# First attention, heads side by side: a batch spread over three steps, and v's remainder moved to VectorE

## The chip, the core and the metric

The kernel runs on one core of a Trainium2 chip. The metric is the time of one launch on the device, in microseconds. Five engines of the core take part: TensorE (PE) multiplies, and loads weights in a queue of its own (PEld); VectorE (DVE), ScalarE (ACT) and GpSimd (POOL) work elementwise; SyncE (SP) starts transfers. Each engine takes its instructions in order, and they wait for each other by semaphores.

## The reference

Two layers, each a gated cross attention and a gated feed-forward part, on 32 batches of 128 positions of 128 features. The change touches the first attention alone:

```python
x = x + tanh(g_xattn[0]) * L0_xattn(layernorm(x), ctx, ctx, w_q, w_k, w_v, w_o)
# L0_xattn: 16 heads of 64
q = (query @ w_q).reshape(B, Q, 16, 64).transpose(0, 2, 1, 3)      # k, v from ctx alike
scores = einsum('bhqd,bhkd->bhqk', q, k) * 64 ** -0.5
attn = softmax(scores, axis=-1)
out = einsum('bhqk,bhkd->bhqd', attn, v)
return out.transpose(0, 2, 1, 3).reshape(B, Q, 1024) @ w_o
```

After it come the first feed-forward part, the second attention and the mixture of experts.

## The kernel before

Four blocks of code run one after the other behind a preparation of weights. The first attention is one of them, lines 592 to 1030. It handles one batch (a tile of 128 x 128) after another; `step(b, ...)` of each engine is the order in which that engine works, written out by hand. PE, DVE and ACT run step 0, then a loop `Fori(0, QUADS)` of seven rounds with four steps in each, then steps 29 to 31, so the loop goes back six times. POOL's loop has two steps in a round.

Precision: every fp32 operand of a matmul is split in two fp16 parts, a high part (ACT rounds the result from its PSUM bank into SBUF) and a remainder (bank minus high part). `product` (L115 to L117) issues three matmuls: high x high, high x low, low x high.

One batch goes through these stages:
- `normalize` (DVE, L748), `turn` (PE, L870 and L871: x and context are transposed into bank 0), `hi_turned` (ACT) and `lo_turned` (DVE, L754).
- `project` (PE) in six units, q0, k0, v0, q1, k1, v1, each of 512 columns (8 heads). They use two banks in turn, `PROJ`, by the parity of the numbers in `UNITS`. `hi_qk` (ACT, L672) and `lo_qk` (DVE, L767) split q and k. For v, `keep_v` (ACT) writes the high part (L679) and then a whole fp32 copy `v32` in SBUF (L682), with which the bank is free; POOL's `lo_v` (L637) subtracts, since POOL doesn't read PSUM.
- `rough` (PE, L911: scores of the high parts), `maxima` (DVE, L772), `turn_peak` (PE, L918) and `keep_peak` (DVE, L760) give each row's offset for the softmax.
- `scores` (PE, L928 and L933) for 8 heads at a time, over both halves of the rows of the array; `exps` (ACT, L689 and L690: exponential in fp32 and in fp16), `group` (POOL, L632: remainder `prob_lo`). A quarter is 4 heads; each of four quarters has its exps and group.
- `times_v` (PE) per quarter, whose 65th column is the row's sum; `norm` (DVE, L779 reciprocal and L782 product), `turn_o` (PE, L957 and L958), `hi_o` (ACT, L696) and `lo_o` (DVE, L790).
- `output` (PE, into bank 7), `residual` (DVE, L796), `statistics` (DVE, L801) and POOL's `layer_norm`.

In step b before, PE works on the scores of batch b, on the last two quarters of batch b-1 and its output, and projects batch b+1; so a batch's attention lies over two steps. The first product of batch b's quarters 0 and 1 comes in the step of its scores.

Of the kernel before, what the change touches and what calls it, by code (L numbers as in the profile page):

```python
# [27 lines left out]
ALU = mybir.AluOpType  # L28
# [3 lines left out]
P = 128  # L32
# [13 lines left out]
def gated_layers(nc, x, ctx, mask, g_xattn, g_ffn, wq0, wk0, wv0, wo0, w_r, w_k, w_v, mu_r, mu_k,  # L46
# [3 lines left out]
    with ExitStack() as whole:  # L50
# [483 lines left out]
        with ExitStack() as att:  # L534
# [7 lines left out]
            v32 = a_sb("v32", [P, 2, 8 * D0])  # L542
# [42 lines left out]
            UNITS = {"q0": 0, "k0": 1, "v0": 2, "q1": 3, "k1": 4, "v1": 5}  # L585
# [31 lines left out]
            @block.gpsimd  # L617
            def _(pool):
                pool.memset(peak[:, :], 0.0).then_inc(blanks_ready, 1)
                pool.memset(v_s[:, :, 0, :, D0:D0 + 1], 1.0).then_inc(blanks_ready, 1)  # L620
                pool.memset(v_s[:, :, 1, :, D0:D0 + 1], 0.0).then_inc(blanks_ready, 1)
                pool.memset(q_slots[:, :, :, :, :, :], 0.0).then_inc(c_blank, 1)
                pool.memset(k_groups[:, :, :, :, :], 0.0).then_inc(c_blank, 1)
                pool.memset(v1[:, :, :, 0, :, D1:D1 + 1], 1.0).then_inc(c_blank, 1)
                pool.memset(v1[:, :, :, 1, :, D1:D1 + 1], 0.0).then_inc(c_blank, 1)
                pool.memset(peak_rows[:, :, :], 0.0).then_inc(c_blank, 1)

                def group(n, par):
# [5 lines left out]
                def lo_v(a, par, j):  # L634
                    pool.wait_ge(v_kept, 2 * a + j + 1)
                    hs = slice(8 * j, 8 * j + 8)
                    pool.tensor_tensor(v_s[:, par, 1, hs, 0:D0], v32[:, j, :].rearrange("p (h d) -> p h d", d=D0),  # L637
                                       v_s[:, par, 0, hs, 0:D0], ALU.subtract).then_inc(v_lo, 1)
# [10 lines left out]
                lo_v(0, 0, 0)  # L649
                step(0, 0)  # L650
                with pool.Fori(0, B // 2 - 1) as i:
                    for j in range(2):
                        step(2 * i + 1 + j, 1 - j)
                        wait_beside(pool, stat_done, 2 * i + 1 + j)
                        layer_norm(pool, 1, 2 * i + j, 2 * i + j, 1)
                step(B - 1, 1, after=False)
                for b in (B - 2, B - 1):
                    pool.wait_ge(stat_done, b + 1)
                    layer_norm(pool, 1, b, b, 1)

            @block.scalar
            def _(act):
# [36 lines left out]
                def step(b, par, kept=0, first=False, after=2):  # L699

                    a, ap = b + 1, 1 - par
                    exps(b, 0)
                    if not first:
                        hi_o(b - 1, 2)
                    if after >= 1:
                        hi_qk(a, ap, "q0")
                        hi_qk(a, ap, "k0")
                    exps(b, 1)
# [4 lines left out]
                    exps(b, 2)  # L713
                    if after >= 2:
                        hi_turned(b + 2, par, kept)
                    exps(b, 3)
                    if after >= 1:
                        hi_qk(a, ap, "q1")
                        hi_qk(a, ap, "k1")
                    hi_o(b, 0)  # L720
                    if after >= 1:
                        keep_v(a, ap, 1)
                    hi_o(b, 1)
# [4 lines left out]
                act.wait_ge(blanks_ready, 3)  # L728
                keep_v(0, 0, 0)
# [3 lines left out]
                keep_v(0, 0, 1)  # L733
# [4 lines left out]
                step(B - 3, 1, 16 * (B // 2 - 1))  # L738
                step(B - 2, 0, after=1)
                step(B - 1, 1, after=0)  # L740
                hi_o(B - 1, 2)
                hi_o(B - 1, 3)

            @block.vector
            def _(dve):
# [16 lines left out]
                def lo_qk(a, par, name):  # L762
# [5 lines left out]
                                      to[:, par, 0, cs, :].rearrange("p c q -> p (c q)"), ALU.subtract).then_inc(qk_lo, 1)  # L768

# [33 lines left out]
                def step(b, par, first=False, after=2):  # L803
                    a, ap = b + 1, 1 - par
                    if after >= 2:
                        normalize(b + 2)
                    if not first:
                        norm(b - 1, 3)
                        lo_o(b - 1, 2)
                    if after >= 1:  # L810
                        lo_qk(a, ap, "q0")
                        lo_qk(a, ap, "k0")
                        maxima(a, 0, 0)
                        maxima(a, 0, 1)
                    if not first:
                        lo_o(b - 1, 3)
                    norm(b, 0)
                    norm(b, 1)
                    if after >= 2:
                        lo_turned(b + 2, par)  # L820
                    if not first:
                        residual(b - 1)
                        statistics(b - 1)
                    if after >= 1:
                        lo_qk(a, ap, "q1")
                        lo_qk(a, ap, "k1")
                    lo_o(b, 0)
# [3 lines left out]
                    norm(b, 2)  # L831
                    if after >= 1:
                        keep_peak(a, ap)
                    lo_o(b, 1)
# [7 lines left out]
                maxima(0, 0, 0)  # L842
                maxima(0, 0, 1)
                lo_qk(0, 0, "q1")
                lo_qk(0, 0, "k1")
                lo_turned(1, 1)
                maxima(0, 1, 0)
                maxima(0, 1, 1)
                keep_peak(0, 0)
# [4 lines left out]
                step(B - 3, 1)  # L854
                step(B - 2, 0, after=1)
                step(B - 1, 1, after=0)
                norm(B - 1, 3)
                lo_o(B - 1, 2)
                lo_o(B - 1, 3)
                residual(B - 1)  # L860
                statistics(B - 1)

            @block.tensor
            def _(pe):
# [8 lines left out]
                def project(a, par, name):  # L873
# [3 lines left out]
                    if name == "q0":  # L877
                        pe.wait_ge(turn_lo, a + 1)
                        ahead(pe, qk_lo, 4 * a)
                    elif name == "k0":  # L880
                        ahead(pe, v_kept, 2 * a)
                    elif name == "v0":
                        pe.wait_ge(qk_lo, 4 * a + 1)
                    elif name == "q1":
                        pe.wait_ge(qk_lo, 4 * a + 2)
                    elif name == "k1":
                        pe.wait_ge(v_kept, 2 * a + 1)
                    else:
                        pe.wait_ge(qk_lo, 4 * a + 3)
# [77 lines left out]
                def step(b, par, ctx_count=0, first=False, after=2):  # L967
                    a, ap = b + 1, 1 - par
                    scores(b, par, 0)
                    if not first:  # L970
                        turn_o(b - 1, 2)
                        times_v(b - 1, ap, 3)
# [3 lines left out]
                    if not first:  # L976
                        turn_o(b - 1, 3)
                    if after >= 1:
                        project(a, ap, "v0")
                        rough(a, ap, 0, 0)  # L980
                    times_v(b, par, 0)
                    scores(b, par, 1)
                    if after >= 2:
                        turn(b + 2, par, ctx_count)
                    times_v(b, par, 1)
                    if not first:
                        output(b - 1)
                    if after >= 1:
                        project(a, ap, "q1")
                        project(a, ap, "k1")  # L990
                    turn_o(b, 0)
                    if after >= 1:
                        rough(a, ap, 1, b + 3 if after >= 2 else B)
                        project(a, ap, "v1")
                    turn_o(b, 1)
                    times_v(b, par, 2)
# [6 lines left out]
                project(0, 0, "v0")  # L1003
# [3 lines left out]
                turn(1, 1, 16)  # L1007
                project(0, 0, "v1")
                rough(0, 0, 1, 2)
# [6 lines left out]
                step(B - 3, 1, 16 * (B // 2))  # L1016
                step(B - 2, 0, after=1)
                step(B - 1, 1, after=0)
                turn_o(B - 1, 2)
                times_v(B - 1, 1, 3)  # L1020
                turn_o(B - 1, 3)
                output(B - 1)
# [1075 lines left out]
```

## Time and profile before

| | us |
|---|---|
| median of 3 runs (1151.45 to 1153.13) | 1151.92 |
| the profiled execution | 1154.26 |
| span of the profiled execution | 1152.5 |
| first attention, from the first transposed input to the last residual | 57.7 to 558.8 |

Busy shares over the whole span: PE 82%, PEld 57%, DVE 68%, ACT 59%, POOL 57%. They are means over stages with different limits. Times in the rows are from the start of the span. A row of a timeline gives start, duration, engine, line, operation, what is written from what is read, shape and count, and in brackets for how long the engine stood idle before and who released it. On DVE and ACT the next instruction can start before the end of the one ahead of it; ends of matmuls are modelled, their starts aren't.

### The profile page before, as it was taken

What the parts mean: (1) busy time and instruction counts of PE and PEld (TensorE: products, weight loads), DVE (VectorE), ACT (ScalarE), POOL (GpSimd) and SP (SyncE); (2) the same over time, 40 slices, a digit from 0 to 9 for tenths busy, and PEclk for the clock granted to TensorE, in tenths of its full rate; (3) what the DMA queues carried; (4) which work ended last, traced back from release to release, by engine and by line L of the source; (5) the groups of instructions that cost most, each with busy time, mean ns of one, the idle gap of its engine ahead of it and who ended that gap; (6) DMA issues with size and microseconds to landing.
All of it is one profiled execution on the core that took longest, in us unless ns stands there. A gap on an engine that the chain in (4) does not pass through costs nothing. (4 is left out here: it accounts for less than half of the span.)

```text
span 1152.5 us, 36599 instructions
## 1 busy us (share of the span) xinstructions
PE 947.2 (82%) x13140; PEld 655.4 (57%) x13185; DVE 780.5 (68%) x1951; ACT 685.1 (59%) x1339; POOL 652.6 (57%) x938
## 2 busy tenths in 40 slices
PE   0478788787878787888674998999958999999997
PEld 0456566665666665666451554555535666666665
DVE  5767667575757575776373786788646777777775
ACT  2257667565756565776261775677645666666654
POOL 3556556564656464666253676778863555555554
PEclk9889999998989898999695999999978999999999
DMA  7610000000000000000000000000000000000000
GB/s 192 166 31 12 12 11 11 10 11 9 11 12 11 10 11 10 11 9 5 1 1 14 15 21 21 6 16 26 6 2 1 11 11 2 9 9 9 9 10 11
DMA packets 36915, 22.10 MB, mean 19 GB/s; under 512 B 20470, under 2 KB 32300, under 8 KB 36780
## 3 DMA queue, kind: packets, MB, share of 16 engines
q1 hardware_dynamic: 35116, 18.85, 6.3%
q8 instruction: 110, 1.80, 0.6%
q10 hardware_dynamic: 1664, 1.25, 0.4%
q14 instruction: 25, 0.20, 0.1%
HBM read 12.74 MB, written 2.10 MB: 13 GB/s over the span
## 5 line engine op out<-in xcount | busy, mean ns | idle before, releaser
L632 POOL TENSOR_TENSOR prob_lo<-prob,prob_hi 128x512 f16<-128x512 f32 x128 | 148.3, 1159 | 158.4 <-ACT prob_hi L690 124.4
L1814 POOL TENSOR_TENSOR g_s<-g,g_s 128x512 f16<-128x512 f32 x128 | 145.5, 1158 | 140.9 <-ACT g_s L1847 140.9
L1360 POOL TENSOR_TENSOR pr_lo<-pr,pr_hi 128x512 f16<-128x512 f32 x128 | 144.2, 1159 | 75.0 <-ACT pr_hi L1427 75.0
L689 ACT ACTIVATE prob<-bank 128x512 f32<-128x512 f32 x128 | 76.4, 596 | 95.8 <-PE bank L933 93.3
L1946 DVE SCALAR_TENSOR_TENSOR g<-bank,cols,silu 128x512 f32<-128x512 f32 x128 | 94.0, 748 | 42.0 <-ACT silu L1840 22.8
L1840 ACT ACTIVATE silu<-bank,cols 128x512 f32<-128x512 f32 x128 | 86.8, 684 | 59.3 <-PE bank L117 58.4
L1426 ACT ACTIVATE pr<-bank 128x512 f32<-128x512 f32 x128 | 80.1, 626 | 40.3 <-PE bank L1648 40.3
L1847 ACT ACTIVATE g_s<-g 128x512 f16<-128x512 f32 x128 | 79.8, 628 | 33.1 <-DVE g L1946 21.3
L115 PE MATMUL bank<-zT,up 128*128 128x512 f16 x256 | 97.8, 382 | 0.0
L116 PE MATMUL bank<-zT,up 128*128 128x512 f16 x256 | 97.8, 382 | 0.0
L117 PE MATMUL bank<-zT,up 128*128 128x512 f16 x256 | 97.6, 381 | 0.0
L772 DVE TENSOR_REDUCE peak<-bank 128x4 bf16<-128x512 f32 x128 | 82.2, 684 | 17.1 <-PE bank L911 16.9
L115 PE MATMUL bank<-down,g_s 128*128 128x128 f16 x512 | 89.2, 219 | 4.5 <-POOL g_s L1814 4.5
L1956 DVE SCALAR_TENSOR_TENSOR acc<-bank,gate,acc 128x128 f32<-128x128 f32 x256 | 72.0, 344 | 27.1 <-PE bank L117 26.5
L928 PE MATMUL bank<-queries,keys 64*128 64x128 f16 x1536 | 71.4, 224 | 21.8 <-issue 21.6
L117 PE MATMUL bank<-down,g_s 128*128 128x128 f16 x512 | 89.0, 219 | 0.0
L116 PE MATMUL bank<-down,g_s 128*128 128x128 f16 x512 | 89.0, 219 | 0.0
L1503 DVE TENSOR_REDUCE peak_rows<-bank 128x4 bf16<-128x512 f32 x128 | 82.9, 689 | 3.8 <-PE bank L1622 3.8
L637 POOL TENSOR_TENSOR v_s<-v,v_s 128x512 f16<-128x512 f32 x64 | 72.0, 1125 | 18.1 <-ACT v L682 15.2
L779 DVE RECIPROCAL inv<-bank 128x4 f32<-128x4 f32 x128 | 22.8, 178 | 86.6 <-PE bank L117 86.6
L1427 ACT ACTIVATE pr_hi<-bank 128x512 f16<-128x512 f32 x128 | 81.1, 634 | 0.0
L115 PE MATMUL bank<-v_s,prob_hi 128*128 128x65 f16 x512 | 62.0, 197 | 18.4 <-DVE o_s L782 18.4
(293 smaller groups left out, 3432.4 us busy)
## 6 DMA issues: line engine op xcount, KB each, us to landing
ctx_in<-ctx SPq DMA_DIRECT2D x32, 64.0 KB, 1.8
ctxT<-xcT SPq DMA_DIRECT2D x32, 64.0 KB, 2.0
q_slots<-q_all SPq DMA_DIRECT2D x32, 64.0 KB, 1.9
x_out<-acc SPq DMA_DIRECT2D x8, 256.0 KB, 2.3
w_s<-L_ffn_W SPq DMA_DIRECT2D x1, 1024.0 KB, 10.1
k_groups<-k_all SPq DMA_DIRECT2D x32, 32.0 KB, 1.9
wq_s<-L_xattn_w_q SPq DMA_DIRECT2D x1, 512.0 KB, 4.2
wk_s<-L_xattn_w_k SPq DMA_DIRECT2D x1, 512.0 KB, 5.3
```

Source lines behind the costliest of these rows:

```text
L115: pe.matmul(to, left[0], right[0], start=start, stop=False)
L116: pe.matmul(to, left[0], right[1], start=False, stop=False)
L117: return pe.matmul(to, left[1], right[0], start=False, stop=stop)
L632: pool.tensor_tensor(prob_lo[:, par, :], prob[:, par, :], prob_hi[:, par, :], ALU.subtract).then_inc(problo_done, 1)
L772: dve.tensor_reduce(peak[:, D0 * i + 4 * r:D0 * i + 4 * r + 4], ROUGH[i][:, :].rearrange("p (h k) -> p h k", k=P), AX.X, ALU.max).then_inc ...
L1360: pool.tensor_tensor(pr_lo[:, g, :], pr[:, g, :], pr_hi[:, g, :], ALU.subtract).then_inc(c_lo, 1)
L1426: act.activation(pr[:, g, :], SCORE1[g][:, :], ACT.Exp, scale=float(D1) ** -0.5)
L1427: act.activation(pr_hi[:, g, :], SCORE1[g][:, :], ACT.Exp, scale=float(D1) ** -0.5)\
L1503: dve.tensor_reduce(peak_rows[:, :, i], ROUGH1[i % 2][:, :].rearrange("p (g k) -> p g k", k=P), AX.X, ALU.max).then_inc(c_max, 1)
L1814: pool.tensor_tensor(g_s[:, e % 2, c, 1, :], g32[:, c, :], g_s[:, e % 2, c, 0, :], ALU.subtract).then_inc(g_lo, 1)
L1840: act.activation(silu[:, c, :], H1B[c][:, :], ACT.Silu, bias=b1_col[:, C * e + c:C * e + c + 1]).then_inc(silu_done, 1)
L1946: dve.scalar_tensor_tensor(out=g32[:, c, :], in0=H3B[c][:, :], scalar=b3_col[:, C * e + c:C * e + c + 1], in1=silu[:, c, :], op0=ALU.add, ...
```

## The change

- `UNITS` becomes q0, k0, q1, k1, v0, v1: the order of the six projections. v0 still goes to the first bank of `PROJ`, v1 to the second.
- `keep_v` writes the high part of v only. `v32` is gone. `lo_v` is DVE's and subtracts straight from the PSUM bank; so the bank is free for the next projection (q0, k0 of the batch behind) when DVE's `lo_v` is done, where it was free after ACT's copy.
- All engines' steps are in a new order. Step b holds: projections and rough scores of batch b+1, scores of batch b and its first two products with v, the last two products, all four turns and the output of batch b-1, the turn of batch b+2. A batch lies over three steps; there is a 33rd step for the tail.
- `normalize` works three batches ahead, not two.

```diff
-            UNITS = {"q0": 0, "k0": 1, "v0": 2, "q1": 3, "k1": 4, "v1": 5}
+            UNITS = {"q0": 0, "k0": 1, "q1": 2, "k1": 3, "v0": 4, "v1": 5}
 # POOL
-                def step(b, par, after=True):
-                    lo_v(b, par, 1)
+                def step(b, first=False):
+                    if not first:
+                        group(G * b - 2, 0)
+                        group(G * b - 1, 1)
                     group(G * b, 0)
                     group(G * b + 1, 1)
-                    if after:
-                        lo_v(b + 1, 1 - par, 0)
-                    group(G * b + 2, 0)
-                    group(G * b + 3, 1)
 # ACT, keep_v
-                                   PROJ[u % 2][:, :].rearrange("p (h d) -> p h d", d=D0), ACT.Copy)
-                    ahead(act, v_lo, 2 * a + j - 1)
-                    act.activation(v32[:, j, :], PROJ[u % 2][:, :], ACT.Copy).then_inc(v_kept, 1)
+                                   PROJ[u % 2][:, :].rearrange("p (h d) -> p h d", d=D0), ACT.Copy).then_inc(v_kept, 1)
 # DVE
+                def lo_v(a, par, j):
+                    dve.wait_ge(v_kept, 2 * a + j + 1)
+                    hs = slice(8 * j, 8 * j + 8)
+                    dve.tensor_tensor(v_s[:, par, 1, hs, 0:D0],
+                                      PROJ[j][:, :].rearrange("p (h d) -> p h d", d=D0),
+                                      v_s[:, par, 0, hs, 0:D0], ALU.subtract).then_inc(v_lo, 1)
 # PE, project
                     if name == "q0":
                         pe.wait_ge(turn_lo, a + 1)
-                        ahead(pe, qk_lo, 4 * a)
+                        ahead(pe, v_lo, 2 * a - 1)
                     elif name == "k0":
-                        ahead(pe, v_kept, 2 * a)
+                        ahead(pe, v_lo, 2 * a)
...
+                        pe.wait_ge(qk_lo, 4 * a + u - 1)
```

The new orders of a full step, with a = b + 1:

```
PE    project q0 k0 (a) | turn_o 0, times_v 2 (b-1) | scores 0 (b) | rough 0 (a) | turn_o 1 (b-1)
      project q1 (a) | times_v 3 (b-1) | project k1 (a) | turn_o 2 (b-1) | turn (b+2) | times_v 0 (b)
      scores 1 (b) | turn_o 3 (b-1) | project v0, rough 1, project v1 (a) | times_v 1 (b)
      output (b-1) | turn_peak (a)
ACT   keep_v 1 (b) | exps 2, 3 (b-1) | hi q0 (a) | hi_o 0 (b-1) | hi k0 (a) | exps 0 (b) | hi_o 1 (b-1)
      hi q1 (a) | exps 1 (b) | hi_o 2 (b-1) | hi_turned (b+2) | hi k1 (a) | hi_o 3 (b-1) | keep_v 0 (a)
DVE   lo q0 (a) | lo_o 0, norm 2 (b-1) | lo k0, maxima 0/0 (a) | lo_o 1, norm 3 (b-1) | maxima 0/1, lo q1 (a)
      lo_o 2 (b-1) | lo_turned (b+2) | lo k1 (a) | norm 0 (b) | lo_o 3 (b-1) | maxima 1/0, 1/1, lo_v 0, lo_v 1 (a)
      norm 1 (b) | residual (b-1) | normalize (b+3) | keep_peak (a) | statistics (b-1)
POOL  group 2, 3 (b-1) | group 0, 1 (b) | layer_norm of an earlier batch
```

## Rows read from the trace of the kernel before

**Rows 1.** Busy time by window (start:end, length, each engine): an ordinary step, a step back.
```profile
234.79:249.00 14.21, 12.24 (x221) 9.40 (x217) 10.27 (x27) 9.98 (x21) 8.95 (x17) 1.00 0.04 10
...
263.21:283.35 20.14, 14.99 (x223) 11.61 (x223) 10.21 (x26) 10.07 (x21) 8.93 (x17) 0.83 0.04 10
```

**Rows 2.** Waits from 100 to 520 us: engine, line, releaser, total us, times, longest.
```profile
DVE inv L779 <- PE bank L117: 75.5, 54, 6.0
...
PE bank L928 <- issue: 21.6, 6, 3.9
```

**Rows 3.** Timeline of PE in ordinary steps: the first matmul of each block.
```profile
232.13 0.40 PE L911 MATMUL bank<-keys,queries 64*128 64x128 f16 x8 [0.46 <-ACT keys L672]
232.46 0.39 PE L115 MATMUL bank<-v,xcT 128*128 128x512 f16 x1
...
233.28 0.30 PE L957 MATMUL bank<-ident,o_s 128*128 128x128 f32 x1
...
233.52 0.19 PE L115 MATMUL bank<-v_s,prob_hi 128*128 128x65 f16 x1
...
239.93 0.20 PE L115 MATMUL bank<-v_s,prob_hi 128*128 128x65 f16 x1
...
240.40 0.34 PE L928 MATMUL bank<-queries,keys 64*128 64x128 f16 x6
...
241.40 0.33 PE L870 MATMUL bank<-ident,xn 128*128 128x128 f32 x1
...
242.44 0.19 PE L115 MATMUL bank<-v_s,prob_hi 128*128 128x65 f16 x1 [0.60 <-DVE o_s L782]
...
242.81 0.22 PE L115 MATMUL bank<-o,oT 128*128 128x128 f16 x1
...
244.14 0.22 PE L115 MATMUL bank<-xcT,q 128*128 128x128 f16 x1
...
244.81 0.22 PE L115 MATMUL bank<-xcT,k 128*128 128x128 f16 x1
```

**Rows 4.** Timeline of DVE in the same step, in stretches without waits.
```profile
246.31 0.69 DVE L767 TENSOR_TENSOR keys<-bank,keys 128x512 f16<-128x512 f32 x1
246.92 0.41 DVE L790 TENSOR_TENSOR oT<-bank,oT 128x256 f16<-128x256 f32 x1
247.25 1.28 DVE L772 TENSOR_REDUCE peak<-bank 128x4 bf16<-128x512 f32 x2
248.45 0.17 DVE L779 RECIPROCAL inv<-bank 128x4 f32<-128x4 f32 x1
248.66 0.42 DVE L782 TENSOR_TENSOR o_s<-bank,inv 128x256 f32<-128x256 f32 x1
249.00 0.28 DVE L760 CAST peakT<-bank 128x128 bf16<-128x128 f32 x1
249.19 0.41 DVE L790 TENSOR_TENSOR oT<-bank,oT 128x256 f16<-128x256 f32 x1
```

**Rows 5.** Timelines of ACT and POOL: from an exponential pair to its remainder, and one copy.
```profile
241.64 0.60 ACT L689 ACTIVATE prob<-bank 128x512 f32<-128x512 f32 x1 [0.66 <-PE bank L933]
242.13 0.59 ACT L690 ACTIVATE prob_hi<-bank 128x512 f16<-128x512 f32 x1
...
242.80 1.16 POOL L632 TENSOR_TENSOR prob_lo<-prob,prob_hi 128x512 f16<-128x512 f32 x1 [0.63 <-ACT prob_hi L690]
...
245.68 0.60 ACT L672 ACTIVATE keys<-bank 128x512 f16<-128x512 f32 x1
```

**Rows 6.** Where the loop goes back: PE's timeline, and the window behind it (clock third from last).
```profile
143.07 0.50 PE L928 MATMUL bank<-queries,keys 64*128 64x128 f16 x6 [3.54 <-issue]
...
143.00:147.90 4.90, 4.83 (x64) 4.60 (x65) 0.94 (x3) 1.71 (x4) 1.16 (x1) 0.50 0.01 3
```

**Rows 7.** Two lines of code: count, duration in ns, first and last start in us.
```profile
L760 DVE CAST peakT<-bank x32: 279/281/291, 69.1 to 540.7; 128x128 bf16<-128x128 f32 x32
...
L796 DVE TENSOR_TENSOR xs<-bank,xs x32: 291/292/293, 92.5 to 558.5; 128x128 f32 x28, 128x128 f32<-128x128 f32 x4
```

More of the change, by code:

```diff
@@ L732, in _ @@
                 hi_turned(1, 1)
-                keep_v(0, 0, 1)
+                act.wait_ge(blanks_ready, 3)
+                keep_v(0, 0, 0)
                 step(0, 0, 16, first=True)
@@ L830, in step @@
                         maxima(a, 1, 1)
-                    norm(b, 2)
+                        lo_v(a, ap, 0)
+                        lo_v(a, ap, 1)
+                    if after >= 0:
+                        norm(b, 1)
+                    if not first:
+                        residual(b - 1)
+                    if after >= 3:
+                        normalize(b + 3)
                     if after >= 1:
                         keep_peak(a, ap)
-                    lo_o(b, 1)
+                    if not first:
+                        statistics(b - 1)
                 normalize(0)
@@ L842, in _ @@
                 maxima(0, 0, 0)
+                lo_qk(0, 0, "q1")
                 maxima(0, 0, 1)
-                lo_qk(0, 0, "q1")
+                lo_turned(1, 1)
                 lo_qk(0, 0, "k1")
-                lo_turned(1, 1)
+                normalize(2)
                 maxima(0, 1, 0)
                 maxima(0, 1, 1)
+                lo_v(0, 0, 0)
+                lo_v(0, 0, 1)
                 keep_peak(0, 0)
@@ L853, in _ @@
                         step(4 * i + j, j % 2)
-                step(B - 3, 1)
+                step(B - 3, 1, after=2)
                 step(B - 2, 0, after=1)
                 step(B - 1, 1, after=0)
[L857 to L861, printed above, removed]
+                step(B, 0, after=-1)
             @block.tensor
@@ L965, in output, with step @@
                     last.then_inc(out_done, 1)
-                def step(b, par, ctx_count=0, first=False, after=2):
+                def step(b, par, ctx_count=0, first=False, after=3):
                     a, ap = b + 1, 1 - par
[L969 to L972, printed above, removed]
                     if after >= 1:
@@ L976, in step @@
                     if not first:
+                        turn_o(b - 1, 0)
+                        times_v(b - 1, ap, 2)
+                    if after >= 0:
+                        scores(b, par, 0)
+                    if after >= 1:
+                        rough(a, ap, 0, 0)
+                    if not first:
+                        turn_o(b - 1, 1)
+                    if after >= 1:
+                        project(a, ap, "q1")
+                    if not first:
+                        times_v(b - 1, ap, 3)
+                    if after >= 1:
+                        project(a, ap, "k1")
+                    if not first:
+                        turn_o(b - 1, 2)
+                    if after >= 2:
+                        turn(b + 2, par, ctx_count)
+                    if after >= 0:
+                        times_v(b, par, 0)
+                        scores(b, par, 1)
+                    if not first:
                         turn_o(b - 1, 3)
@@ L979, in step @@
                         project(a, ap, "v0")
[L980 to L985, printed above, removed]
+                        rough(a, ap, 1, b + 3 if after >= 2 else B)
+                        project(a, ap, "v1")
+                    if after >= 0:
+                        times_v(b, par, 1)
                     if not first:
                         output(b - 1)
[L988 to L996, printed above, removed]
                     if after >= 1:
@@ L1007, in _ @@
                 turn(1, 1, 16)
+                project(0, 0, "v0")
+                rough(0, 0, 1, 2)
                 project(0, 0, "v1")
-                rough(0, 0, 1, 2)
                 turn_peak(0)
@@ L1015, in _ @@
                         step(4 * i + j, j % 2, 32 * i + 16 * (j // 2) + 32)
-                step(B - 3, 1, 16 * (B // 2))
+                step(B - 3, 1, 16 * (B // 2), after=2)
                 step(B - 2, 0, after=1)
                 step(B - 1, 1, after=0)
[L1019 to L1022, printed above, removed]
+                step(B, 0, after=-1)
         with ExitStack() as ffn:
```

104 lines of the change are left out of this document (48 added, 56 removed).

## The prediction

> **What bounds the kernel now.** I first asked where in the span the changed stage lies. The start of the copy of the peaks (L760), once per batch, marks the batches: batch 0 at 69.1 us, batch 31 at 540.7, and the stage's last residual follows at 558.5 [rows 7]. Everything after that is untouched. Next, the busy time of one ordinary step of 14.21 us [rows 1]: PE 12.24, DVE 10.27, ACT 9.98, POOL 8.95, at full TensorE clock. No engine is full, so the step is bound by waits. The list of waits names them: above all DVE's reciprocal for the product with v (75.5 us in 54 waits) [rows 2]. That is one batch's own chain: scores, exponential, POOL's remainder, product, normalization, turn, copies. Two quarters of a batch run nearly end to end, with too little of the next batch in between. A second kind of step costs more: where the loop of four steps goes back (six times), a step takes some 20 us [rows 1]. There PE waits 3.54 us for nothing that the profile shows, and then runs at a granted 0.50, the lower of its two levels (1.2 GHz) [rows 6]; six such waits sum to 21.6 us [rows 2].
>
> So the question is what a step costs once the chain is laid over three steps: then the fullest engine should set it, and I lay that step out.
>
> **VectorE's work in the new step.** What counts is the distance from one start to the next with nothing waited for [rows 4]: a remainder of q or k 0.61, a remainder of o 0.33, a pair of maxima 1.20 (0.60 each), a normalization 0.55, the peaks' copy 0.20. Not in the rows, so estimated from these by size: remainder of the turned input 0.33 (as o's, same 256 elements), residual and statistics 0.22 each (as the peaks' copy, 128 elements), the input's normalization 0.30 (above the copy, below o's remainder). New are two remainders of v of 512 elements from PSUM. Lower bound 0.60 (maxima, 512 elements), upper 0.69, the whole duration of q's and k's remainder with the same operand types; the strided destination could push it to the top, so I take 0.64. Two of the four normalizations wait for a turn as well, for which I add 0.08 each. Sum: 4x0.61 + 4x0.60 + 4x0.55 + 0.16 + 4x0.33 + 0.33 + 2x0.64 + 0.44 + 0.30 + 0.20 = 11.07 us.
>
> **TensorE's work.** By the starts of neighbouring blocks [rows 3]: projection of q or k 0.67 (four), of v 0.82 (two), rough scores 0.33 (two), turn of o 0.24 (four), product with v 0.37, or 0.47 where scores follow (two each), scores 1.00 and 0.90 (the second with no change of row height behind it, my estimate), output 1.33, turn of x and context 0.28 and of the peaks 0.12 (estimates from a turn of o and one small matmul). Sum 11.2 us. Nothing is added here.
>
> **ACT and POOL** lose work: two copies of v in fp32 a step, at 0.49 as for any 512 elements [rows 5], and POOL two remainders. Off the bound, these are worth nothing by themselves. POOL's loss frees nothing but delay: no remainder of v stands in front of prob's any more.
>
> **Do the waits fit?** Put 0 at the start of project(q0). With the lengths above, PE's blocks start at: q0 0, k0 0.67, turn 1.33, product 1.58, scores 2.05, rough 2.95, turn 3.28, q1 3.53, product 4.20, k1 4.57, turn 5.24, turn of x 5.49, product 5.87, scores 6.34, turn 7.38, v0 7.63, rough 8.45, v1 8.78, product 9.60, output 9.97, peaks 11.30; end 11.42. ACT's copy of q0 can start 0.87 after the projection does (244.81 to 245.68), lasts 0.60, and DVE starts 0.03 behind it, at 246.31 in the rows [rows 3 to 5]: 1.50. So DVE: lo_q0 1.50, lo_o 2.18, norm 2.51, lo_k0 3.06, maxima 3.67, lo_o 4.68, norm 5.01, maxima 5.64, lo_q1 6.24, lo_o 6.85, lo_turned 7.18, lo_k1 7.51, norm 8.12, lo_o 8.75, maxima 9.08, lo_v 10.28 and 10.92, norm 11.56, residual 12.11, normalize 12.33, the peaks' copy 12.63, statistics 12.83; end 13.05. That is 11.55 after its start, so the step is 11.55. Two waits are in it: 0.07 for the first turn's copy, and 0.41 at the second lo_o. There the block of scores ends at 2.95, the exponential starts 0.24 to 0.35 behind (block over at 241.40, exponential at 241.64 [rows 3, 5]), and hi_o, which lo_o needs, stands behind that exponential on ACT.
>
> What is late next? Project(q0) and (k0) now stand behind lo_v on DVE, and with them all of PE's queue, ACT's copies and DVE's next step. They are released at 11.1 and 11.7 and wanted at 11.55 and 12.2: a cover of 0.4 to 0.5, and once it is gone each 0.1 us of delay is 0.1 us a step. ACT's keep_v of the second half starts at 9.6, well before DVE reaches lo_v at 10.92. The next scores want the peaks' copy, done at 12.9 and wanted at 13.6. An exponential pair takes 0.49 + 0.59 to its end, POOL starts 0.08 later and takes 1.16 [rows 5]; each of the four remainders is done 0.1 to 0.4 before PE reaches its product. normalize(b+3) writes the one buffer that turn(b+2) has read at 5.8. SP's loads and copies of the context follow the turns, a step early as before. PE's 11.2 is the lower bound of a step.
>
> **The step back of the loop** stays: the body has the same matmuls and seven rounds. It costs now 5.3 us a time on average (31 steps: 540.7 - 69.1 = 471.6, less 31x14.21, is 31 over six). After it PE runs at half clock [rows 6]. There, waits on other engines now hide a part; with PE nearly full, less is hidden. I take 6.0, with 5.3 and 8 as bounds (3.6 of waiting, and 4.9 us at half clock cost 2.4).
>
> **Front and tail.** Batch 0: v0 now comes after q1 and k1, both remainders of v and a third input stand before the peaks' copy; I place it at 69.5 instead of 69.1. Step 0 has no older batch; by the same layout its interval is 12.1. In the tail, counted from the last peaks' copy, scores are over at 1.6, POOL's first two remainders at 4.3 and 5.5, the second scores at 5.7, the last two remainders at 8.4 and 9.6, the last product at 10.2, its normalization, turn and both copies at 12.5, output and residual at 14.2. I take 14.5, since TensorE may be at half clock with so little to do; now it is 558.5 - 540.7 = 17.8 [rows 7].
>
> **Sum.** 69.5 + 12.1 + 30x11.55 + 6x6.0 + 14.5 = 478.6, against 558.5: 79.9 us less. The profiled execution (span 1152.5, time 1154.26) would come to 1074.4; it lies 2.3 above the median of the runs, 1151.92, so the forecast is 1072.0.
>
> **Rivals.**
> - *DVE needs its full durations.* Does an instruction of DVE start before the one ahead of it has ended? The rows say so: keys' remainder, 246.31 + 0.69 = 247.00, and the next starts at 246.92 [rows 4]. If in the new mixture, with more waits between them, this overlap went, DVE would need 4x0.69 + 4x0.64 + 4x0.63 + 4x0.41 + 0.41 + 2x0.69 + 0.29 + 0.36 + 0.28 + 0.29 = 12.5, with 0.5 of waits 13.0 a step: 1.45x30 = 43 us more, 1116. Any other loss of 1 to 2 us a step (the covers of 0.1 to 0.5 above are thin) comes out here too. [...]
> - *Slower: the waits move with the work.* DVE now idles 14.21 - 10.27 = 3.94 a step [rows 1]. Its queue is in a fixed order, and the two remainders of v, now in it, hold the banks that q0 and k0 of the next batch are projected into: a ring from project(q0) over ACT and the whole of DVE's queue back to project(q0). If the ring keeps DVE's idle time of before, a step is 10.27 + 1.38 + 3.94 = 15.6, and 69.5 + 12.1 + 30x15.6 + 32 + 14.5 = 596, 38 slower: 1190. It decides once DVE idles over 2.6 us a step. Against it: the layout finds 0.5, since 75.5 us over some 27 steps, 2.8 of the 3.94, are waits for the product [rows 2], and in the new order a whole other batch's work stands between scores and product.
> - *Nothing gained*: the two cancel at 14.2 us a step, about 1150.
>
> **How the numbers follow.** Forecast (up to 12.2 us a step) 0.64; full durations or a like loss 0.28; slower 0.06; no change 0.02. The likeliest case alone spans 1059 (PE's 11.2 and 5.3 at the step back) to 1092. The range runs from 1059 up into the first rival, to 1112. About 0.2%, 2.3 us, can be told from no change: faster 0.92, same 0.02, slower 0.06.
>
> **What will show it.** Right: peaks' copies 11.4 to 11.8 us apart, DVE idle under 1 us a step, no wait of over 0.2 at project(q0) and (k0), remainders of v at 0.6 to 0.7 us, six long steps 5.3 to 8 us longer than the others, the last residual near 479 us. Wrong: DVE's starts apart by whole durations (first rival); PE waiting for lo_v at each step's start (the ring); or PE waiting for "issue" outside the six places, since no stretch of the trace of before runs its matmuls as densely for a whole step.

## The result and the profile after

| | before | forecast | after |
|---|---|---|---|
| median of the runs | 1152.53 | 1072.0 | 1055.19 (1054.22 to 1057.65) |
| span of the profiled execution | 1152.5 | | 1054.3 |
| first peaks' copy | 69.1 | 69.5 | 71.8 |
| first interval of the peaks' copies | | 12.1 | 10.86 |
| ordinary step | 14.21 | 11.55 | 11.16 (mean of 24) |
| a step back, above that | 5.3 (mean) | 6.0 | 3.9 (mean of six) |
| last peaks' copy to last residual | 17.8 | 14.5 | 17.06 |
| last residual | 558.5 | 478.6 | 458.06 |

All times in us. The ratio to the kernel before, run beside it, is 0.9157, interval 0.9136 to 0.9179: 97 us less, where 80 were forecast. The time lies just below the range (1059 to 1112). "Mean of 24" counts every step behind the first interval that isn't a step back; the last two of them are short (10.53 and 10.76), the full ones take 11.14 to 11.44.

The two lines of code that mark the stage, as in [rows 7]:
```profile
L754 DVE CAST peakT<-bank x32: 275/278/280, 71.8 to 441.0; 128x128 bf16<-128x128 f32 x32
```
```profile
L797 DVE TENSOR_TENSOR xs<-bank,xs x32: 278/280/292, 93.3 to 458.1; 128x128 f32 x28, 128x128 f32<-128x128 f32 x4
```
Three stretches from one peaks' copy to the next, with the columns of [rows 1]: an ordinary step, a step back, and a step back with a dip of the clock.
```profile
202.45:213.70 11.25, 11.19 (x221) 9.51 (x218) 10.85 (x29) 8.78 (x20) 6.59 (x15) 1.00 0.06 15
224.93:239.46 14.53, 12.54 (x242) 10.87 (x242) 11.01 (x29) 9.24 (x20) 6.56 (x15) 1.00 0.05 12
127.79:143.73 15.94, 14.14 (x241) 12.32 (x242) 11.06 (x28) 9.23 (x20) 6.55 (x15) 0.89 0.05 11
```
In the ordinary step PE is busy for 11.19 of 11.25 us; it was 12.24 of 14.21 [rows 1]. The bound has gone from waits to an engine that is full; since ends of matmuls are modelled, this is a reading, which experiments 5 to 7 and 10 test. The second row still has clock 1.00 and costs 3.3 more than the first; the third, at 0.89, costs 4.7 more.

The waits from 100 to 430 us, with the columns of [rows 2]:
```profile
DVE queries L761 <- ACT queries L664: 17.8, 6, 3.5
PE bank L115 <- issue: 17.5, 6, 3.1
...
DVE oT L791 <- ACT oT L685: 8.5, 29, 0.8
```
DVE's 75.5 us of waiting for the product [rows 2] are gone. What is left on DVE is 8.5 us in 29 steps at one place (0.29 a step), and six waits at the steps back, which only pass on the one that PE has there. That one is 17.5 us in six, against 21.6 [rows 2].

DVE in an ordinary step, to be laid beside [rows 4]:
```profile
205.76 0.42 DVE L791 TENSOR_TENSOR oT<-bank,oT 128x256 f16<-128x256 f32 x1 [0.17 <-ACT oT L685]
...
207.25 0.68 DVE L761 TENSOR_TENSOR queries<-bank,queries 128x512 f16<-128x512 f32 x1
207.85 0.41 DVE L791 TENSOR_TENSOR oT<-bank,oT 128x256 f16<-128x256 f32 x1
...
211.27 1.28 DVE L767 TENSOR_TENSOR v_s<-bank,v_s 128x512 f16<-128x512 f32 x2
212.47 0.17 DVE L780 RECIPROCAL inv<-bank 128x4 f32<-128x4 f32 x1
```
Starts still overlap: a remainder of q is followed after 0.60, not after its 0.68. The pair of remainders of v takes 1.20 from start to start, 0.60 each. There is one wait, 0.17 long in this step.

### The profile page after: what moved, and what is told of

Read it like the earlier page. It is cut to its first block and busy times, and to the rows that moved or that the text cites. A ratio compares the mean times of both kernels' runs of the same rounds, so it can differ in the third digit from the quotient of the medians.

```text
span 1054.3 us, 36382 instructions
## 1 busy us (share of the span) xinstructions
PE 910.4 (86%) x13140; PEld 650.8 (62%) x13185; DVE 799.2 (76%) x2015; ACT 647.4 (61%) x1275; POOL 576.5 (55%) x874
## 5 line engine op out<-in xcount | busy, mean ns | idle before, releaser
L679 ACT ACTIVATE prob_hi<-bank 128x512 f16<-128x512 f32 x128 | 78.6, 614 | 0.0
L685 ACT ACTIVATE oT<-bank 128x256 f16<-128x256 f32 x128 | 50.9, 398 | 38.9 <-PE bank L962 38.8
L932 PE MATMUL bank<-queries,keys 64*128 64x128 f16 x1536 | 65.5, 218 | 0.0
L791 DVE TENSOR_TENSOR oT<-bank,oT 128x256 f16<-128x256 f32 x128 | 53.3, 416 | 15.5 <-ACT oT L685 15.5
```

## The experiments

The forecast said: DVE at 11.07 and PE at 11.2 are nearly equal, a step takes 11.55, a step back 6.0 more. The trace after shows a shorter step and cheaper steps back. So the questions were: what sets the step of 11.16, what a step back is made of, and which part of the change brought the gain. A ratio is to the kernel before on the same chip.

### 1. PE's loop written out
```diff
-                with pe.Fori(0, QUADS) as i:
-                    for j in range(1, 5):
-                        step(4 * i + j, j % 2, 32 * i + 16 * (j // 2) + 32)
+                for b in range(1, B - 3):
+                    step(b, b % 2, 16 * (b // 2) + 32)
```


> The changed kernel (1055 us) with TensorE's loop of seven rounds written out as 28 steps; the other engines keep their loops. Theory A: of the 3.9 us by which a step back is longer than another step, all comes from TensorE's branch (3.3 to 3.8 us in its queue, six times) and the half clock behind it. Then six times 3.9, 23 us, go: 1032, steps all at 11.1 to 11.3. Rival B: what shows at the branch is instructions arriving too slowly for so dense a queue; written out, the same wait comes back elsewhere in the stream, and the time stays at 1045 to 1056. Rival C: VectorE's or ScalarE's own loops step back as dearly and come to light: 1040 to 1050, with waits for them once in four steps.

Measured: 1027.77 (1025.19 to 1029.93), ratio 0.8921 [0.89, 0.8942], 27 below the changed kernel. No long steps are left, and no stretch at half clock among the steps. An ordinary step:
```profile
191.40:202.45 11.05, 11.05 (x221) 9.54 (x218) 10.65 (x29) 8.78 (x20) 6.60 (x15) 1.00 0.06 15
```
PE is busy for the whole of it. So 11.05 is PE's own work with constants in its waits; the other 0.1 to 0.2 in the changed kernel goes with the loop. That it is the loop's counting is a guess. DVE can do its part in 11.05 or less.

### 2. The same steps in rounds of two
```diff
-                with pe.Fori(0, QUADS) as i:
-                    for j in range(1, 5):
-                        step(4 * i + j, j % 2, 32 * i + 16 * (j // 2) + 32)
+                with pe.Fori(0, 2 * QUADS) as i:
+                    for j in range(1, 3):
+                        step(2 * i + j, j % 2, 16 * i + 16 * (j // 2) + 32)
```


> The changed kernel with TensorE's loop as 14 rounds of two steps, so 13 steps back in place of 6. Theory A: every step back costs 3.9 us whatever the length of the body: 7 x 3.9 = 27 more, 1082. Rival D: the cost hangs on the length of the body (870 instructions in place of 1740), and a short one goes back for nothing: 23 less, 1032, with no wait of 3 us left.

Measured: 1026.97 (1024.93 to 1027.26), ratio 0.8913 [0.8898, 0.8928]. Thirteen jumps back instead of six, and 28 us less: the view that a jump has a fixed price falls. In the profiled executions 23 of it lie in the stage (last residual at 435.05, in the changed kernel at 458.06); some 6 come behind it, where the loop of the second attention goes back once, in 3.66 us in the changed kernel and in 0.21 here, though no edit touched it. PE's branch at the loop's line, first the changed kernel, then rounds of two (count, then shortest, median and longest in ns; the shortest is the last one, which isn't taken):
```profile
L1025 PEldq COMPARE_BRANCH  x7: 83/3512/3772, 125.7 to 417.6; - x7
```
```profile
L1025 PEldq COMPARE_BRANCH  x14: 76/207/246, 100.9 to 393.7; - x14
```
The profile has a queue of its own for instructions (packets, MB). The changed kernel, with as many packets as the kernel before, and then rounds of two:
```profile
q8 instruction: 110, 1.80, 0.7%
```
```profile
q8 instruction: 43, 0.70, 0.3%
```
Where the branch takes 3.5 us, 67 more packets of 16 KB are fetched during the run. They come with the rounds: nine in one round of the changed kernel (125.6 to 175.1 us), and none at all from 105 to 395 us with rounds of two. The branch itself is the waiting that the profile called "issue", and it goes with the fetching of code. Fetching alone shows no wait: with the loop written out (experiment 1), 46 packets come in the same stretch, and PE never waits for "issue" there.

The Trainium skill, "Runtime: NRT & Kernel Launch", section "Instruction fetch mechanics", says that a taken branch whose target isn't in the "current 2-page window" forces a fetch before execution can go on. The trace agrees that dear branches come with fetched code; but the round of experiment 6, 1719 records of PE's queue long, goes back in 0.21 us with no packet from 120 to 390 us, so more than two packets' worth of code stays at hand here. The same section gives TensorE a store of 2048 instructions. From one branch to the next, PE's queue holds 1843 to 1855 records in rounds of four, fewer than that, and they are fetched anew; whether a record is one instruction, and what else takes room in the store, no run shows.

### 3. The second part alone, in the old order
The kernel before, with `v32` and POOL's `lo_v` taken out, and DVE's `lo_v` put behind `norm(b, 1)` and behind `lo_o(b, 1)`:
```diff
+                    if after >= 1:
+                        lo_v(a, ap, 0)
...
+                    if after >= 1:
+                        lo_v(a, ap, 1)
```


> The kernel before, in its old order, with only the second part of the change: v's remainder on VectorE from PSUM, no fp32 copy, no work of it on GpSimd. Theory: the old step of 14.21 us is a chain of waits, VectorE idles 3.9 us in it and takes the 1.2 us in its gaps at best; the part alone brings nothing: 1148 to 1175 (14.1 to 14.9 a step). Rival: the relief of ScalarE (1 us a step) and GpSimd (2.3 us) was what held the chain: under 1135.

Measured: 1152.88, ratio 1.0013 [0.9998, 1.0027].
```profile
236.52:250.73 14.21, 12.24 (x221) 9.41 (x217) 11.34 (x29) 9.00 (x19) 6.68 (x14) 1.00 0.04 10
```
Against [rows 1], DVE works 1.07 more, ACT 0.98 and POOL 2.27 less, and the step is 14.21 as before. DVE's wait for the product falls from 75.5 us in 54 waits [rows 2] to 60.7 in 55: the added work fills idle time, and the freed engines change nothing.

### 4. The new order alone
The changed kernel with `v32` and POOL's `lo_v` back, in front of POOL's groups of the step:
```diff
-                        lo_v(a, ap, 0)
-                        lo_v(a, ap, 1)
...
+                def step(b, par, first=False):
+                    lo_v(b, par, 0)
```


> The changed kernel with the second part undone: ScalarE writes the fp32 copy of v again and GpSimd takes the remainder, in the new order. Theory: the order alone carries the gain. VectorE has 9.9 us of work a step, TensorE's 11.15 bounds, ScalarE with 1 us more still fits: 1050 to 1062. Rival: the remainder on GpSimd stands in front of the remainders of the probabilities and its products come late, or ScalarE's copies delay the copy of q0: over 1075 (0.7 us a step or more).

Measured: 1065.06 (1062.84 to 1065.57), ratio 0.9245 [0.9228, 0.9261], 3 above the range expected.
```profile
202.95:214.45 11.50, 11.30 (x220) 9.46 (x218) 9.62 (x26) 9.64 (x22) 8.75 (x17) 1.00 0.05 13
```
The order alone brings 7.5%, some 87 us. The second part brings 0.3 a step on top of it, about 10 us in all (0.9245 to 0.9157), and only there. What it takes away can be read in this trace. ACT copies the high part of v's second half at 212.17, as soon as it is projected, writes the fp32 copy at 212.66, and takes the exponentials of the older third quarter only at 213.14; POOL's remainder follows, and PE's product of that quarter starts at 215.68, 11.52 behind the same product at 204.16. That is the step, and it is the ring of waits that experiment 7 finds at 11.02, longer by one copy of 0.48. No run takes out that copy alone.

### 5 to 7. Less work for DVE, for PE, for both
DVE's remainder of v on 8 of the 64 columns of each head; two products instead of three in the projections of q and k (the third is left out); both together.
```diff
-                    dve.tensor_tensor(v_s[:, par, 1, hs, 0:D0],
+                    dve.tensor_tensor(v_s[:, par, 1, hs, 0:8],
...
```
```diff
-                            last = product(pe, to[:, i * P:(i + 1) * P], ...)
+                            here = to[:, i * P:(i + 1) * P]
+                            pe.matmul(here, w[:, 0, c * P:(c + 1) * P], xcT[:, par, 0, rows], start=True, stop=False)
+                            last = pe.matmul(here, w[:, 0, c * P:(c + 1) * P], xcT[:, par, 1, rows], start=False, stop=True)
```


> The changed kernel with VectorE's two remainders of v cut from 64 to 8 columns a head (the other columns of the remainder stay zero): VectorE has some 0.9 us less work a step. Theory: the step of 11.2 us is TensorE's own work, with VectorE (11.05 at most, as the written-out TensorE run shows) close behind; so nothing comes of it: steps 11.1 to 11.2, time 1051 to 1057. Rival 1, VectorE sets the step, as the forecast had it: 10.4 to 10.6 a step, some 20 us less, 1035. Rival 2, a chain of waits through v's remainder: about the same as rival 1, but with TensorE still waiting.

Measured: 1049.71, ratio 0.9108 [0.9082, 0.9133], just below the range expected; nearly all steps take 11.15 to 11.24, as in the changed kernel, and the last residual is at 457.89 (458.06), so the profile shows no gain in the stage. The remainder of v now takes 0.22 instead of 0.68, and the step doesn't move: DVE isn't the bound.
```profile
200.27:211.42 11.15, 11.15 (x221) 9.51 (x218) 10.42 (x29) 8.78 (x20) 6.57 (x15) 1.00 0.06 15
```

> The changed kernel without the third product (low part of the weights) in the projections of q and k: 16 matmuls of 0.056 us less a step, 0.89 us of TensorE's work. Theory: VectorE is close behind, so only the distance to it comes back: steps 10.95 to 11.1, 3 to 8 us less in all, 1047 to 1052. Rival, TensorE alone sets the step and VectorE has room: 10.3 to 10.4 a step, 26 us less, 1029.

Measured: 1024.98, ratio 0.8901 [0.8874, 0.8927]. The step is 11.08 (median), in the range expected, but the time is far below it. The branch shows why: with 16 matmuls and their weight loads less in each step, the round of four steps is 1719 records long, and its branches are short.
```profile
L1026 PEldq COMPARE_BRANCH  x7: 76/208/238, 122.1 to 389.1; - x7
```
That is the same number of rounds, and of jumps, as in the changed kernel. So not the number of steps in a round decides: rounds of 929 and of 1719 records go back in 0.21 us, those of 1843 to 1855 in 3.3 to 3.9. In experiment 2 it is the length, as the loop starts at the same place; here the code ahead of the loop is shorter too, and its place may have a part in it.

> Both of the above cuts together (v's remainder cut to 8 columns a head, no third product in the projections of q and k). Theory of two nearly equal engines: together they bring what neither does alone, steps 10.2 to 10.5, 1028 to 1036. Rival, a chain of waits at 11.2 that neither engine's work sets: 1047 or more.

Measured: 1022.1, ratio 0.8882 [0.8853, 0.891]. A miss: steps of 11.02 (median), not 10.2 to 10.5. Two engines have less to do and the step hardly moves, so there is a third limit just under PE's. The trace shows a ring of waits. PE, ACT and POOL of this kernel, from a product of a batch's third quarter to the same product a step later:
```profile
187.61 0.19 PE L115 MATMUL bank<-v_s,prob_hi 128*128 128x65 f16 x1 [0.16 <-issue]
...
195.21 0.38 PE L117 MATMUL bank<-v,xcT 128*128 128x512 f16 x1
...
195.63 0.60 ACT L670 ACTIVATE v_s<-bank 128x512 f16<-128x512 f32 x1 [0.48 <-PE bank L117]
196.12 0.59 ACT L678 ACTIVATE prob<-bank 128x512 f32<-128x512 f32 x1
196.60 0.60 ACT L679 ACTIVATE prob_hi<-bank 128x512 f16<-128x512 f32 x1
...
197.37 2.28 POOL L631 TENSOR_TENSOR prob_lo<-prob,prob_hi 128x512 f16<-128x512 f32 x2 [1.19 <-ACT prob_hi L679]
...
198.63 0.19 PE L115 MATMUL bank<-v_s,prob_hi 128*128 128x65 f16 x1 [0.15 <-issue]
```
ACT takes the exponentials of a quarter whose scores have long been there, but behind the copy of v's second half, which waits 0.48 for project(v1). That copy, the exponentials, POOL's remainder (1.16) and then the product follow each other without slack, and PE comes back to project(v1) only after its whole order: 187.61 to 198.63 is 11.02, the step.

### 8. Without the cover at the step back
One wait at the end of each round: PE goes back only when its own last matmul, that of `turn_peak`, has ended, so none is queued while it goes back.
```diff
+                        if j == 4:
+                            pe.wait_ge(peak_turned, 4 * i + j + 2)
```


> The changed kernel in which TensorE, at the end of each round of four steps, first waits until its own last matmul is done before it goes back. Theory: in the changed kernel the branch begins 0.7 us before the last matmuls start, and that part of its 3.5 us is hidden, which is why a step back is cheaper than in the kernel before; with the wait it begins 0.2 us or more after: 0.9 to 1.0 us a round more, six times, and half clock more often behind the longer gap (1.5 us each for the three rounds that have none now): 1060 to 1067. Rival: the step back is cheaper since the denser TensorE keeps its clock, and the branch's start does not matter: no change, 1053 to 1057.

Measured: 1070.76 (1068.94 to 1072.94), ratio 0.9288 [0.9262, 0.9314], 15 above the changed kernel and a little more than expected. A step back, PE's last matmul of a round and the first of the next, here and then in the changed kernel, where the branch begins at 125.7:
```profile
177.09 0.22 PE L922 MATMUL bank<-ident,peak 128*128 128x128 bf16 x1
...
181.26 0.29 PE L115 MATMUL bank<-xcT,q 128*128 128x128 f16 x1 [3.95 <-issue]
```
```profile
126.39 0.22 PE L922 MATMUL bank<-ident,peak 128*128 128x128 bf16 x1
129.59 0.28 PE L115 MATMUL bank<-xcT,q 128*128 128x128 f16 x1 [2.98 <-issue]
```
The branches are as long as before (3.3 to 3.5), but from the start of the last matmul to the next one it is now 3.94 to 4.25, against 2.85 to 3.34 in the changed kernel and 3.65 to 4.10 in the kernel before. All six steps back get a stretch at half clock, and a step back costs 6.4. In the changed kernel the branch begins 0.70 before the last matmul does, so the queue still has work while code is fetched; in the kernel before it began 0.08 after it, and here, with the added wait, 0.4 after it.

### 9. The kernel before, in rounds of two
The edit of the second experiment on the kernel before.

> The kernel before, with PE's loop written as 14 rounds of two steps in place of seven rounds of four; the work and its order are unchanged. Theory: the steps back cost by the length of PE's loop body alone, whatever the order, so the 13 branches take about 0.2 us each here, the six waits of 3.6 us (21.6 us together) and the half clock behind them (some 2 us each) vanish, and the time falls by about 30, to 1118 to 1124 (to 1114 if the second attention's own branch becomes short as well, as it did in the changed kernel with rounds of two). Ordinary steps stay at 14.2. Then the new order by itself is worth 1120 - 1027 = 93, and the 97 of the change hold 4 to 8 that its cheaper steps back gave. Rival: in the old order the stall is hidden behind waits anyway, and most of the 5.3 us of a step back is something else: then the time falls by less than 15, to over 1136.

Measured: 1116.4 (1115.17 to 1119.13), ratio 0.9703 [0.9678, 0.9727]: 34 less, of which some 4 lie behind the stage in the profiled execution, for the reason told in experiment 2. All its ordinary steps stay at 14.2.
```profile
L1013 PEldq COMPARE_BRANCH  x14: 76/208/243, 110.4 to 480.0; - x14
```
So the old order has the same dear branches for the same reason. With short rounds in both (and the second attention's branch short in both), the change is worth 1116.4 - 1027.0 = 89; the other 8 of its 97 us are its cheaper steps back.

### 10. The ring cut
Experiment 7 with one swap in ACT's order:
```diff
+                    if not first:
+                        exps(b - 1, 2)
                     if after >= 0:
                         keep_v(b, par, 1)
                     if not first:
-                        exps(b - 1, 2)
                         exps(b - 1, 3)
```


> The kernel with less work for both PE and DVE (it leaves out the third of the three products in the projections of q and k, and 56 of the 64 columns of each head in the remainder of v), and ACT takes the exponentials of the older batch's third quarter ahead of the high part of v's second half, not behind it. Theory: without this swap the step stood at 11.02 because of a ring of waits: product of the older quarter on PE, then project(v1), then ACT's keep_v, then the exponentials, then POOL's remainder, then the same product in the next step. The swap cuts the ring, since the exponentials no longer wait for project(v1): steps fall to 10.3 to 10.8, the time to 1000 to 1015. Rival 1: another engine or ring (DVE with a longer normalization of the input beside POOL, PE's register work) holds the step at 10.9 to 11.05, and the time stays at 1018 to 1024. Rival 2: keep_v, now 1.1 later, holds DVE's remainder of v and with it the next projections: steps over 11.1, time over 1025.

Measured: 1012.34 (1010.46 to 1012.88), ratio 0.8794 [0.8776, 0.8813].
```profile
205.19:215.96 10.77, 10.48 (x205) 8.59 (x202) 9.97 (x29) 8.78 (x20) 6.71 (x15) 1.00 0.05 12
```
Steps of 10.73 (median) instead of 11.02, with the same work: the ring held the step, and the swap cuts it. PE is busy for 10.48 of 10.77; it now waits for DVE's remainder of o at a turn of o (8.3 us in 26 waits from 100 to 380 us). What holds that wait no run shows.

### 11. The swap with the whole work
Experiment 2 with the same swap.

> The changed kernel with all its work, PE's loop as 14 rounds of two steps, and ACT's swap (exponentials of the older third quarter ahead of the high part of v's second half). Theory: with the whole work PE itself sets the step (11.2), so cutting the ring brings nothing: steps 11.15 to 11.3, time 1024 to 1029, the same as with rounds of two alone (1027.0). Rival 1: PE's gaps in front of the third and fourth product are part of the 11.2, and the swap takes 0.1 to 0.2 off each step: 1020 to 1023. Rival 2: the later keep_v delays DVE's remainder of v, the banks for q0 and k0 come free later, and each step gets 0.2 to 0.6 longer: 1033 to 1046.

Measured: 1026.3 (1024.67 to 1027.79), ratio 0.8914 [0.8894, 0.8935]; steps 11.28 (median). No change from the second experiment, as the theory had it: with the whole work PE is full, and a ring just below it costs nothing.

## Why the prediction was right and wrong

**Right.** The step is now bound by an engine and not by waits; the chain of one batch is hidden (DVE's wait for the product 75.5 to 0). The second rival, a ring through the remainders of v and project(q0), doesn't hold the step: no wait at project(q0) or (k0) outside the steps back. The first rival falls too: DVE's starts overlap as they did. PE's sum of 11.2, made from the starts of its blocks, was the step itself (11.16; 11.05 with constants); its terms as listed add up to 11.25, and the layout, which gives the turn of x 0.38 and the second scores 1.04, ends at 11.42. The remainder of v at 0.60 was at the lower bound.

**Wrong: the ordinary step, 11.55 for 11.16, 9.4 us over 24 steps.** The step that failed is "That is 11.55 after its start, so the step is 11.55". I laid one step out from a start at which every engine is ready, and counted 0.48 of DVE's waits (0.07 and 0.41) into the period. But DVE follows PE by waits in a fixed order. If it comes late to one wait, the releaser is already done at the next, and the wait shrinks. A further pass of the layout, with PE's 11.2 to 11.25 as the period, would have shown it: DVE starts 0.30 to 0.35 later than in the first pass, which uses up the wait of 0.07 and most of the 0.41, and what is left, 0.13 to 0.18, is what DVE's 11.07 lacks to PE's sum. The trace has 0.17 in the step shown, 0.29 in the mean. Experiments 5 and 6 show the same: DVE relieved, no change; PE relieved, the step falls, though by 0.1 only, as the ring of 11.02 (experiments 7 and 10) comes next.

**Wrong: the step back, 17.55 for 15.08 (mean), 14.8 us over six.** The steps that failed are the lower bound of 5.3, "with PE nearly full, less is hidden", and the mechanism behind it. I took the wait for a fixed stop that other engines' waits had partly hidden. It is a branch in PE's queue of instructions, of the same length in both kernels (3.3 to 3.8). What hides it is PE's own queued matmuls: the kernel before waited for keys and maxima at the end of each step (12.5 and 8.2 us in 27 waits each, from 100 to 520 us), and reached the branch with its matmuls done; the changed kernel reaches it 0.70 early. The stop got shorter by that, and the stretches at half clock behind it went from six (five of 6.8 us and one of 3.4) to three of 3.4. Experiment 8 takes the cover away: 6.4, close to my 6.0, though its added wait makes the stop some 0.2 longer than in the kernel before. So the price was about right for a kernel without cover. "The body has the same matmuls", my reason that it stays, fits too: the branch is as long as it was, with about as many records in a round. I did not know that it hangs on that.

**Wrong the other way: the tail, 17.06 for 14.5.** I placed the last batch's four turns beside its quarters. In the 33rd step they stand behind the output of batch 30, one after another through one bank. DVE, PE and ACT of the changed kernel there:
```profile
450.04 0.29 DVE L797 TENSOR_TENSOR xs<-bank,xs 128x128 f32<-128x128 f32 x1 [1.06 <-PE bank L117]
...
450.48 0.30 PE L961 MATMUL bank<-ident,o_s 128*128 128x128 f32 x1 [0.48 <-DVE xs L797]
...
450.93 0.39 ACT L685 ACTIVATE oT<-bank 128x256 f16<-128x256 f32 x1 [0.99 <-PE bank L962]
...
451.35 0.42 DVE L791 TENSOR_TENSOR oT<-bank,oT 128x256 f16<-128x256 f32 x1 [0.68 <-ACT oT L685]
...
451.92 0.30 PE L961 MATMUL bank<-ident,o_s 128*128 128x128 f32 x1 [0.63 <-DVE oT L791]
...
456.13 0.23 PE L115 MATMUL bank<-o,oT 128*128 128x128 f16 x1 [0.93 <-DVE oT L791]
```
Each turn is a round trip PE, ACT, DVE, PE of 1.44, and all four stand between the residual of batch 30 (450.04) and the last output (456.13).

**Front.** The first peaks' copy is 2.3 later than forecast. The first normalized input begins at 52.69, before at 50.30, so the load in the preparation ended later in this execution; in the second experiment, with the same front, it begins at 50.4 and the copy is at 69.5, the forecast. The first interval was 1.2 shorter than laid out. Together: -9.4 -14.8 +2.6 +2.3 -1.2 = -20.5, the 478.6 less the 458.06. What follows the stage took 596.2, before 594.0. That leaves 18.3 in the profiled execution; the medians differ by 16.8, as it lay 0.9 above the median and not 2.3.

**The range** ended at 1059 because both its terms stood at their bounds there, PE's 11.2 and 5.3 at the step back. (Worked out, they give 14.7 less than 1072.0, which is 1057.3; the time lies below that too.) The first held, but for 0.04. The second was today's cost taken for a lower bound, though the change rewrites what stands around the branch. With a bound of 3.3 (the branch alone, no lower clock) the lower end would have been some 12 lower, and would have held the time.

## What to carry to other kernels

When work is laid out by hand over several engines, go through the period twice: a wait of the first pass is often only the start's, and the period is then the fullest engine's own work, or a ring of waits just below it that shows once that engine is relieved (11.16, then 11.02 here; with the ring cut 10.73, whose bound stays open). Before a wait for "issue" is costed, read the branch's own duration and the instruction queue's packets: a loop body that is fetched anew in each round pays some 3.5 us and perhaps a lower clock behind it. Shorter rounds of the same steps took both away in the old order (34 us) and in the new one (28 us, and with 1026.97 a version that beats both kernels); a few us of each came from another loop behind the stage, whose branch became short with them.

## What the runs showed of the hardware that was not expected

A branch of PE is cheap or dear by what lies between two of them: in the first attention 0.21 us at 929 and at 1719 records of its queue, 3.3 to 3.9 at 1843 to 1855. Length isn't all of it. The branch of the second attention, with 1716 to 1732 records and no edit, is long (3.3 to 3.9) in every kernel with rounds of four and where the loop was written out, and short in those with rounds of two; in experiment 6 it takes 3.32 where the first attention's takes 0.21. So where a loop lies in the program matters too, and what of that decides stays open. A dear branch doesn't stop matmuls that are already queued; in the changed kernel they hid 0.7 us of it.

The normalization of the input on DVE became slower in the new order. The line in the kernel before, in the changed one, and in experiment 7 (shortest, median, longest in ns):
```profile
L748 DVE TENSOR_SCALAR xn<-xs,mean,rstd x32: 337/361/7382, 50.3 to 513.0; 128x128 f32 x28, 128x128 f32<-128x128 f32 x4
```
```profile
L742 DVE TENSOR_SCALAR xn<-xs,mean,rstd x32: 334/476/7381, 52.7 to 419.3; 128x128 f32 x28, 128x128 f32<-128x128 f32 x4
```
```profile
L742 DVE TENSOR_SCALAR xn<-xs,mean,rstd x32: 336/956/5405, 49.8 to 386.6; 128x128 f32 x28, 128x128 f32<-128x128 f32 x4
```
One of them in experiment 7, to be laid beside POOL's row at 197.37 there, whose first remainder of prob ends at 198.53:
```profile
197.65 0.96 DVE L742 TENSOR_SCALAR xn<-xs,mean,rstd 128x128 f32 x1
```
It ends 0.08 after POOL's instruction does, and so it is in every kernel where the two meet: in the loop's steps, a normalization that starts while POOL works on a remainder ends 0.08 to 0.18 after that one, whether 0.87 of it was left (experiment 7, 0.955 long), 0.39 (the changed kernel, 0.475), 0.27 (experiment 1, 0.357) or 0.29 (the kernel before, beside a remainder of v, 0.365). Where none runs at its start (experiments 4 and 10), it takes 0.34. So the normalization waits for POOL's instruction to end, and the new order only changes how much of that is left. POOL's next remainder in turn, where it starts during the normalization, ends 1.02 to 1.04 after it in the changed kernel, where it takes 1.16 itself, so it too starts late. As DVE isn't the bound, this cost the step nothing: in experiment 5 the normalization takes 0.95, and the steps stay.
